# Attention written out instead of a loop over its middle pairs, and one PSUM bank of first scores with three of second scores

## What was changed

The loop over pairs 2 to 13 is gone: all 16 pairs are written out on each engine, and waits compare with constants. The register counts and the marks that followed waits (`pass_wait`) go with it. The four banks of scores are divided anew: first scores have one bank, so that a unit waits for the unit just before it to be taken, and second scores rotate over three, so that most items wait for the item three before.

```diff
+SCORE_BANK = [0, 1, 2] * 5 + [1]
+
+
+def items_since(j):
+
+    return next(back for back in range(1, ITEMS + 1) if SCORE_BANK[j - back] == SCORE_BANK[j])
...
         first_bank, second_bank, att_bank, shared_bank = bank[0:2], bank[2:4], bank[4:6], bank[6:8]
+        fine_bank, score_bank = bank[0], bank[1:4]
...
-        def over_pairs(eng, emit, count=None, per_turn=0):
-
-            for i in (0, 1):
-                emit(i, Step())
-            with eng.Fori(0, 6) as turn:
-                if count:
-                    count.enter(turn, per_turn)
-                for i in (2, 3):
-                    emit(i, Step(turn * 2))
-            if count:
-                count.leave(6)
-            for i in (14, 15):
-                emit(i, Step())
+        def over_pairs(emit):
+
+            for i in range(PAIRS):
+                emit(i, plain)
...
-                                   second_bank[j % 2][:, :].rearrange("p (u w) -> p u w", u=2)[:, :, 0:width],
+                                   score_bank[SCORE_BANK[j]][:, :].rearrange("p (u w) -> p u w", u=2)[:, :, 0:width],
                                    ACT.Exp).then_inc(exp_done, 1)
...
-                step.wait(pe, max_taken, UNITS * n + unit - 1, 2 * UNITS)
+                step.wait(pe, max_taken, UNITS * n + unit)
...
-                        last = nc.tensor.matmul(first_bank[unit % 2][blk * WINDOW:(blk + 1) * WINDOW, k * BAND:(k + 1) * BAND],
+                        last = nc.tensor.matmul(fine_bank[blk * WINDOW:(blk + 1) * WINDOW, k * BAND:(k + 1) * BAND],
...
-                step.wait(pe, exp_done, ITEMS * n + j - 1, 2 * ITEMS)
+                step.wait(pe, exp_done, ITEMS * n + j - items_since(j) + 1)
                 for u in range(2):
                     h = 2 * heads + u
-                    last = nc.tensor.matmul(second_bank[j % 2][:, u * 256:u * 256 + width],
+                    last = nc.tensor.matmul(score_bank[SCORE_BANK[j]][:, u * 256:u * 256 + width],
```

More of the change, by code:

```diff
@@ L123, with wait @@
 SHARED = shared_bank_order()
-SHARED_PER_PAIR = 16
 class Step:
[L130 to L139, removed]
+    def wait(self, eng, sem, at):
+        if at > 0:
+            eng.wait_ge(sem, at)
+plain = Step()
 class Count:
     def __init__(self, eng, sem):
-        self.eng, self.sem, self.n, self.extra = eng, sem, 0, None
+        self.eng, self.sem, self.n = eng, sem, 0
     def link(self, ins):
@@ L151, in link @@
         self.n += 1
-        self.eng.wait_ge(self.sem, self.n if self.extra is None else self.extra + self.n)
+        self.eng.wait_ge(self.sem, self.n)
     def mark(self, ins):
@@ L160, in settle @@
         self.eng.wait_ge(self.sem, self.n)
[L162 to L167, removed]
 def build(nc, x, wq, bq, wk, bk, wv, bv, wo, bo, wr, wgu, wdn, wg, wu, wd, cst, mask_q, mask_k, tok, out):
@@ L279, in build @@
         blank_made, blanks_stored = sem("blank_made"), sem("blanks_stored")
-        prepared, waits_passed = sem("prepared"), sem("waits_passed")
+        prepared = sem("prepared")
         stats_done, moments_done, rstd_done = sem("stats_done"), sem("moments_done"), sem("rstd_done")
@@ L322, in wait_last @@
             for b, at in last.items():
-                step.wait(eng, sems[b], at, SHARED_PER_PAIR // 2)
+                step.wait(eng, sems[b], at)
         def shared_wait_out(eng, uses, step):
@@ L359, in over_sorted @@
                 emit(s)
-        def pass_wait(eng):
-            eng.sem_inc(waits_passed, 1)
         def wait_count(eng, s, value):
@@ L383, in load_xnT @@
                     shared_wait_out(sp, [("up", i - 2, 1)], step)
-                    pass_wait(sp)
-                src = xnT_dram[i] if step.ahead is None else xnT_dram[bass.ds(step.ahead + i, 1), :, :].rearrange("a p n -> (a p) n")
+                src = xnT_dram[i]
                 sp.dma_start(xnT[i % 2][:, :], src).then_inc(xnT_loaded[i % 2], 16)
@@ L390, in stack_parts @@
                 i, half = n // 2, (n % 2) * SEQ
-                step.wait(sp, parts_made, 2 * i + 2, 2)
-                pass_wait(sp)
+                step.wait(sp, parts_made, 2 * i + 2)
                 if n >= SLOTS:
-                    step.wait(sp, second_out, ITEMS * (n - SLOTS + 1), 2 * ITEMS)
-                    pass_wait(sp)
+                    step.wait(sp, second_out, ITEMS * (n - SLOTS + 1))
                 for row, q_part, k_part in zip(PART_ROWS, Q_PARTS, K_PARTS):
-                    both = parts_of(n // 2 if step.ahead is None else 1)[:, q_part:3 + k_part + 1:3 + k_part - q_part, half:half + SEQ]
+                    both = parts_of(n // 2)[:, q_part:3 + k_part + 1:3 + k_part - q_part, half:half + SEQ]
                     sp.dma_start(stack[n % SLOTS][row, :, :, :].rearrange("p h c n -> p (h c n)"), both).then_inc(stack_loaded[n % SLOTS], 16)
@@ L405, in store_rest @@
             def store_rest(i, step):
[L407 to L415, removed]
+                step.wait(sp, bo_added, i + 1)
+                sp.dma_start(out_by_chunk[i], x_res[:, i * PT:i * PT + PT, :]).then_inc(out_stored, 16)
             for i in (0, 1):
@@ L440, in pair @@
                     stack_max(2 * i + 3, step)
-            over_pairs(sp, pair)
+            over_pairs(pair)
             sp.wait_ge(second_out, ITEMS * (BATCHES - 1))
@@ L487, in _ @@
                 nc.gpsimd.tensor_copy(send[:, g, :, 0:D], x_res[:, g * PT:g * PT + PT, :]).then_inc(send_made, 1)
-            plain = Step()
             def scatter(g):
@@ L586, in take_xnT @@
                 if c in (2, 3):
-                    wait_last(act, shared_out, [("q", c - 2, 0), ("k", c - 2, 0)], Step())
+                    wait_last(act, shared_out, [("q", c - 2, 0), ("k", c - 2, 0)], plain)
                 act.activation(chunkT[c % 2], turn_bank[c % 2][:, :], ACT.Copy).then_inc(xnT_done, 1)
@@ L600, in take_qk @@
                 if what == "q":
-                    step.wait(act, parts_made, 2 * i, 2)
+                    step.wait(act, parts_made, 2 * i)
                     if i >= 2:
                         for n in (2 * i - 2, 2 * i - 1):
-                            step.wait(act, stack_loaded[n % SLOTS], 96 * (n // SLOTS + 1), 48)
+                            step.wait(act, stack_loaded[n % SLOTS], 96 * (n // SLOTS + 1))
                 full, part, scale, bias = (q32, 0, DH**-0.5, bqs) if what == "q" else (k32, 3, 1.0, bk_sb)
-                act.activation(parts_of(i if step.ahead is None else 1)[:, part, :], shared_bank[b][:, :], ACT.Identity, bias=bias[:, :], scale=scale)
+                act.activation(parts_of(i)[:, part, :], shared_bank[b][:, :], ACT.Identity, bias=bias[:, :], scale=scale)
                 act.activation(full[:, :], shared_bank[b][:, :], ACT.Identity, bias=bias[:, :], scale=scale).then_inc(shared_used[b], 1)
@@ L611, in take_max @@
                 b = shared_wait_out(act, [("max", n, 0)], step)
-                step.wait(act, max_loaded, 16 * n, 32)
+                step.wait(act, max_loaded, 16 * n)
                 act.activation(maxT[:, :], shared_bank[b][0:3 * HEADS, 0:SEQ // 2].bitcast(BF16), ACT.Copy).then_inc(shared_used[b], 1)
             def take_att(n, step):
-                step.wait(act, att_added, QUADS * (n + 1), 2 * QUADS)
+                step.wait(act, att_added, QUADS * (n + 1))
                 wait_last(act, shared_out, [("turn", n - 1, 0)], step)
@@ L637, in batch @@
                     width = K_ITEM[item(j)[1]][2]
-                    step.wait(act, second_out, ITEMS * n + j + 1, 2 * ITEMS)
-                    step.wait(act, att_added, QUADS * n + j // 2 - 1, 2 * QUADS)
+                    step.wait(act, second_out, ITEMS * n + j + 1)
+                    step.wait(act, att_added, QUADS * n + j // 2 - 1)
                     act.activation(probs[:, j % 4, :, 0:width],
-                                   second_bank[j % 2][:, :].rearrange("p (u w) -> p u w", u=2)[:, :, 0:width],
+                                   score_bank[SCORE_BANK[j]][:, :].rearrange("p (u w) -> p u w", u=2)[:, :, 0:width],
                                    ACT.Exp).then_inc(exp_done, 1)
@@ L685, in pair @@
                 batch(2 * i + 1, i, step)
-            over_pairs(act, pair)
+            over_pairs(pair)
             take_att(BATCHES - 1, plain)
@@ L742, in project_first @@
             def project_first(what, i):
-                b = shared_open(pe, (what, i, 0), Step())
+                b = shared_open(pe, (what, i, 0), plain)
                 nc.tensor.matmul(shared_bank[b][:, :], (wq_sb if what == "q" else wk_sb)[:, :], chunkT[i][:, :],
@@ L748, in project @@
                 b = shared_open(pe, (what, i, 0), step)
-                step.wait(pe, xnT_loaded[i % 2], 16 * (i // 2 + 1), 8)
+                step.wait(pe, xnT_loaded[i % 2], 16 * (i // 2 + 1))
                 nc.tensor.matmul(shared_bank[b][:, :], (wq_sb if what == "q" else wk_sb)[:, :], xnT[i % 2][:, :],
@@ L768, in first_scores @@
                 if unit == 0:
```

(42 more changed lines are left out.)

## The computation

```python
xn = layernorm(x)
# attention: 16 heads of 8, a query sees itself and the 31 keys before it
scores = where(allowed, Q @ K.T / sqrt(8), -inf)
att = softmax(scores) @ V @ Wo.T + bo
# feed-forward: one of 16 experts for each token, and a shared one for all
expert = one_hot(argmax(xn @ wr.T)) * sigmoid(xn @ wr.T)
routed = (up * silu(gate)) @ down[e]          # gate, up = (score * xn) @ gate_up[e]
shared = silu(xn @ wg.T) * (xn @ wu.T) @ wd.T
out = x + att + routed + shared
```

## The kernel as it stood

| | |
|---|---|
| median of 3 runs | 747.2 us (745.56 to 748.89) |
| the profiled execution | 750.24 us, span 748.4 us |
| busy: PE, DVE, ACT, POOL | 624.5, 395.9, 388.8, 311.4 us |
| mean granted clock of PE | 0.909 of full speed |
| attention stage (first to last second scores on PE) | 88 to 579 us |
| 461 to 491 us (a turn of the loop begins): PE busy, granted clock | 23.82 of 30 us, 0.89 |
| 500 to 530 us (inside a turn): PE busy, granted clock | 28.61 of 30 us, 1.00 |

### Profiler output for the unedited kernel

One profiled execution on the slowest core, in us unless ns is written; L12 is line 12 of the kernel. 1 busy time (PEld: TensorE's weight loads), 2 busy tenths in 40 slices (PEclk: granted clock), 3 DMA queues, 4 the chain that ended last, 5 costly groups with the idle time before them and its releaser, 6 DMA issues.

```text
span 748.4 us, 24847 instructions
## 1 busy us (share of the span) xinstructions
PE 624.5 (83%) x9044; PEld 410.1 (55%) x9044; DVE 395.9 (53%) x1000; ACT 388.8 (52%) x1042; POOL 311.4 (42%) x351
## 2 busy tenths in 40 slices
PE   3768869889769996995997799699999899999970
PEld 2657526556446655563664566455755566665540
DVE  4671667966436552662645366355641366665540
ACT  3665244556436563663654466366557355555530
POOL 4653000148704241450523123043030388888885
PEclk9855679999889998997999899899999899999995
DMA  9553288255552643545264243433513155555530
GB/s 257 170 127 114 57 185 191 50 108 110 151 108 66 120 119 60 135 107 107 73 128 111 44 101 72 93 67 75 102 41 74 20 72 73 71 67 70 70 38 0
DMA packets 113457, 71.23 MB, mean 95 GB/s; under 512 B 9728, under 2 KB 106624, under 8 KB 113344
## 3 DMA queue, kind: packets, MB, share of 16 engines
q1 hardware_dynamic: 82512, 43.69, 27.9%
q0 software_dynamic: 15696, 15.10, 12.0%
q10 hardware_dynamic: 15136, 10.78, 5.5%
HBM read 21.26 MB, written 23.36 MB: 60 GB/s over the span
## 4 chain that ended last, share of the span: by engine, by line
PE 48%; issue 9%; DMA 9%; DVE 5%; POOL 3%; ACT 2%; SPq 2%; POOLq 0%; ACTq 0%; DVEq 0%
PE bank L811 8%; PE bank L790 8%; PE bank L763 7%; PE bank L959 6%; DMA stack<-parts 4%; DMA out<-stack 4%; PE bank L841 3%; PE bank L777 3%; PE bank L948 3%; POOL out L550 3%; SPq L398 2%; PE bank L838 2%; PE bank L756 2%; PE bank L941 1%; DVE neg_max L1117 1%
## 5 line engine op out<-in xcount | busy, mean ns | idle before, releaser
L640 ACT ACTIVATE probs<-bank 128x320 f32<-128x320 f32 (+1 forms) x512 | 194.6, 411 | 180.2 <-PE bank L790 175.1
L790 PE MATMUL bank<-stack 123*128 123x160 bf16 (+1 forms) x1024 | 137.0, 234 | 49.8 <-issue 32.4
L520 POOL TENSOR_TENSOR x_res<-x_res,bo_sb 128x512 f32<-128x512 f32 x16 | 21.3, 1329 | 327.4 <-DVE x_res L1148 327.4
L790 PEld LDWEIGHTS bank<-stack 123*128 123x128 bf16 x1024 | 78.5, 100 | 144.0 <-issue 80.5
L1117 DVE TENSOR_REDUCE neg_max<-bank 128x8 f32<-128x512 f32 x128 | 87.6, 688 | 109.8 <-PE bank L777 106.6
L550 POOL DMA_INDIRECT out<-stack x80 | 124.5, 1556 | 27.1 <-issue 17.1
L811 PE MATMUL bank<-probs,v_sb 128*18 128x160 f32 (+1 forms) x2048 | 116.9, 300 | 3.6 <-issue 3.5
L959 PE MATMUL bank<-gu_sb,stack 128*128 x160 | 82.8, 600 | 0.2 <-ACT stack L696 0.2
L512 POOL DMA_INDIRECT sorted_keep<-send,slot x64 | 67.1, 1049 | 27.5 <-issue 14.6
L777 PE MATMUL bank<-stack 120*32 120x64 bf16 x4096 | 62.6, 201 | 1.9 <-issue 1.1
L777 PEld LDWEIGHTS bank<-stack 120*32 120x32 bf16 x4096 | 59.5, 101 | 6.7 <-issue 1.6
(11 more groups left out here) (131 smaller groups left out, 1005.9 us busy)
## 6 DMA issues: line engine op xcount, KB each, us to landing
stack<-parts SPq DMA_DIRECT2D x180, 128.0 KB
sorted_keep<-blank ACTq DMA_DIRECT2D x10, 528.0 KB, 8.2
stack<-sorted_keep SPq DMA_DIRECT2D x80, 66.0 KB, 2.0
x_res<-in_x SPq DMA_DIRECT2D x16, 256.0 KB, 5.0
xnT_keep<-dn_sb ACTq DMA_DIRECT2D x16, 256.0 KB, 3.3
xnT<-xnT_keep SPq DMA_DIRECT2D x16, 256.0 KB
gu_sb<-in_wgu POOLq DMA_DIRECT2D x16, 256.0 KB
out<-x_res SPq DMA_DIRECT2D x15, 256.0 KB, 6.2
```

What stands on the lines that cost most here:

```text
L640: act.activation(probs[:, j % 4, :, 0:width], second_bank[j % 2][:, :].rearrange("p (u w) -> p u w", u=2)[:, :, 0:width], ACT.Exp).then_in ...
L790: last = nc.tensor.matmul(second_bank[j % 2][:, u * 256:u * 256 + width], stack[n % SLOTS][0:ROWS_K, h, 1, k0:k0 + P], stack[n % SLOTS][0: ...
```

## Forecast, written ahead of the run

Attention was taken as bound by PE, which stands still at the loop's turns. Stops, clock, third bank, units ahead of attention and late reductions summed as 747 - 32 - 10 - 3 + 4 + 4 = 710 us, range 699 to 727 us.

## Timing with the edit

The edit saved 4.4% of the run time.

| | before | after |
|---|---|---|
| median | 746.99 us (4 runs) | 713.88 us (712.01 to 716.84, 4 runs) |
| ratio to before | | 0.9559 (95% interval 0.952 to 0.9598) |
| span of the profiled execution, mean granted clock | 748.4 us, 0.909 | 710.2 us, 0.924 |
| before attention; attention; after it (in that profile) | 88.1; 490.8; 169.5 us | 92.9; 449.7; 167.6 us |
| PE busy in attention, granted clock | 422.49 us, 0.94 | 414.66 us, 0.97 |

33 us were gained, 4.4%. The span fell by 38.2 us, more than the medians did, because the profiled execution before (750.24 us) lay above its median and the one after (712.01 us) was the fastest of its four. By stage, attention gave 41.1 us and the stage behind it 1.9 us; the stage ahead of it took 4.8 us more.

The account below looks back on a forecast made before the run.

Parts of the forecast that it names:

- five jumps back on PE: At the loop's turns in attention: PE's five stops, up to 7.80 us each, vanish once written out; minus 32 us.
- The share of the clock: Just after each stop in attention: PE runs at a lowered clock, some 2 us lost per stop; minus 10 us.
- The bank of first scores: Each unit waits for DVE's 0.69 us reduction of the last: plus 4 us ahead of attention, plus 4 us in 30 batches.
- late reductions: In 30 batches, DVE's other work makes its reduction of first scores late at times; plus 4 us.
- third bank of second scores: In attention: shortens only PE's wait for ACT's probabilities, 9.7 us in 380 us; minus 3 us.
- PE waiting out the whole reduction at each unit: DVE late at nearly all 128 units, 0.69 us each: 88 us, kernel about 790 us; chance of slower 0.03.
- Transfers that the stops had hidden: Lesser adverse form: transfers of the stacks become the limit, leaving 725 us; no chance of its own given.

## Review

### Why the prediction was right, and where it was off

The change replaced a loop over twelve of sixteen pairs by written-out code, and moved one of two PSUM banks from first scores to second scores. The forecast was 710 us from 747; 713.88 us were measured.

**The main cause: five jumps back on PE.** The forecast was that PE stands still at each turn of the loop for no wait that the profile shows, 32.4 us in five stops, and that about 2 us of slow clock follow each: minus 42 us together. This held. With the pairs written out and the banks left alone the kernel took 705.39 us against 748.99 us, minus 43.6 us; attention was shorter by 35.6 us of PE's idle time and 8.2 us of its busy time. Whose stop it is, the profile of before didn't say; written out on PE alone, with the others still looping, the kernel took 706.98 us against 751.18 us, and with only PE looping 747.4 us. That it is the jump and not the waits on computed values shows in the loop of three turns of four pairs: 725.13 us, two stops in place of five, 8.0 us less for each jump saved. The share of the clock is seen around a stop, here the one from 343.0 to 350.8 us (windows of the kernel before; the granted clock is the third figure from the end):

```profile
343.00:346.00 3.00, 0.00 (x1) 0.10 (x1) 0.16 (x1) 0.27 (x1) 0.00 (x0) 1.00 0.47 146
346.50:356.00 9.50, 5.20 (x96) 4.17 (x96) 1.87 (x4) 2.02 (x5) 0.00 (x0) 0.50 0.39 63
350.00:360.00 10.00, 9.20 (x200) 7.76 (x200) 4.55 (x11) 4.16 (x11) 0.00 (x0) 0.68 0.16 29
```

and the timeline there, where a group of four matmuls of second scores takes 0.69 us, then 0.60, and at 370.78 us 0.44:

```profile
350.80 0.69 PE L790 MATMUL bank<-stack 123*128 123x160 bf16 x4 [7.80 <-issue]
...
356.00 0.60 PE L790 MATMUL bank<-stack 123*128 123x160 bf16 x4
...
370.78 0.44 PE L790 MATMUL bank<-stack 123*128 123x160 bf16 x4
```

The clock stayed full while PE stood idle from 343 to 346 us, was at its lower level, 0.50 or 1.2 GHz, from 346.5 us, still inside the stop, until 356 us, and full again from 357 us. So PE worked some 5 us at the lower clock; 0.68 is a mixture of the full 2.4 GHz and the lower 1.2 GHz within these 10 us. The mean over attention rose from 0.94 to 0.98 with the stops gone and the banks left alone.

The Trainium skill, page "Runtime: NRT & Kernel Launch", section "Instruction fetch mechanics", says that instructions are prefetched in sequence only, and that "a taken branch whose target isn't in the current 2-page window forces a DMA fetch of the target page before execution can continue". The trace agrees with it as far as it shows: the stop comes at the jump, on the engine that jumps, with nothing waited for, and two instruction packets of 16 KB move in the 8 us around it, one in the 8 us ahead. The queue of the stretch from 343 to 351 us and of the whole spans before and after:

```profile
q8 instruction: 2, 0.03, 1.8%
```

```profile
q8 instruction: 89, 1.46, 0.8%
```

```profile
q8 instruction: 74, 1.21, 0.7%
```

Written-out code, more of it in memory, moves fewer instruction bytes in this queue than the loop did. How many follows PE's loop alone: 89 packets in all three kernels in which PE takes six turns, whatever the banks and the other engines did, 80 with three turns of four pairs, and 74 in all four with PE written out. That is three packets more for each jump back of PE.

Their times fit as well. In the stop above, the queue moves one packet between 343.2 and 344.3 us and one between 347.7 and 349.2 us, and none between them or from the second until PE goes on:

```profile
q8 instruction: 1, 0.02, 5.4%
```

```profile
q8 instruction: 1, 0.02, 5.9%
```

PE loads a single tile of weights at 345.85 us, 1.6 us behind the first packet, and goes on at 350.80 us, 1.6 us behind the second. In all 17 stops of the four kernels that have them, 5.67 to 9.89 us long, PE goes on 1.2 to 1.7 us after such a packet has landed. So the length of a stop goes with the arrival of PE's code. No run changed the packets by themselves: that PE waits for them fits every stop, but it is argued from these times and counts, and not shown by an experiment.

**The bank of first scores: a term forecast somewhat low.** The forecast took plus 4 us ahead of attention, where the units follow one another, and plus 4 us for late reductions within it, against minus 3 us for the third bank of second scores: plus 5 us. Ahead of attention it held: attention began at 92.9 us instead of 88.1 (88.3 with the pairs written out and the banks left alone). For the whole of the bank change, the changed kernel stands 8.5 us above the one written out with the banks left alone (713.88 and 705.39 us, measured beside different runs of before; by the ratios it is 0.0137 of 749 us, 10 us, give or take 4.5 when the two intervals are put together), and the same change within the loop cost 6.9 us, give or take 2.4. So the term was forecast at 5 us and measured at 7 to 10 by the medians; by the spans of single profiled executions it is 6.4 and 5.5 us. It was forecast low by some us, and the noise is nearly as large. The single bank alone, with two banks for second scores, cost 11.7 us by the medians and 7.0 us by the spans, against 8 forecast. In the profiles most of it lies ahead of attention, 4.6 us in the changed kernel and 5.5 us with the single bank alone; attention itself grew by 2.7 us (forecast: 4 minus 3) and by 1.0 us (forecast: 4), so the profiles do not show that late reductions cost clearly more there than forecast. Where the rest of the difference in the medians lies stays open.

Late reductions do occur in attention. The place is here, in the changed kernel, where DVE's products of the shared expert come before the reduction and the next unit of first scores has to wait:

```profile
298.30 0.69 DVE L1132 SCALAR_TENSOR_TENSOR hT<-gated,bank 128x512 f32<-128x512 f32 x1
...
299.81 0.69 DVE L1088 TENSOR_REDUCE neg_max<-bank 128x8 f32<-128x512 f32 x1 [0.83 <-remote]
...
300.56 0.74 PE L751 MATMUL bank<-stack 120*32 120x64 bf16 x32 [0.96 <-DVE neg_max L1088]
```

Six stops of 0.93 to 0.96 us stand in this place of six pairs in a row, between 241 and 385 us (the profile puts two of them down to "issue"). The products are only part of the delay: behind them DVE stands idle for another 0.83 us (0.80 to 0.83 us in each of the six places), put down to "remote"; what it waits for there is not known.

**The third bank.** Forecast at minus 3 us, because PE would wait less for ACT's probabilities. Between the changed kernel and the one with a single bank of first scores and two of second scores, the medians differ by 3.2 us, with intervals that overlap, and the spans by 0.6 us. From 180 to 560 us PE's wait went from 9.7 us before to 9.2 us only, but its long piece was never a matter of banks: ACT itself was held up by transfers. From 215 to 480 us, clear of that piece, it is 1.9 us with three banks and 5.5 us with two (3.8 us with two banks of each kind). So the wait did shorten by about what was forecast; the gain in the kernel's time is not shown.

**What was feared.** PE waiting out the whole reduction at each unit (about 790 us) didn't come: such waits add up to 5.5 us between 180 and 560 us, or to 7.6 us with three more before first scores that the profile puts down to "issue". Transfers that the stops had hidden did become a wait, but a small one: ACT waited for the reads of the split projections 8.5 us before, 11.1 us after and 13.8 us with the pairs written out and the banks left alone, from 180 to 540 us.

### What to carry to other kernels

Where a long loop body on PE is bound by PE, look at the first instruction after each jump back: here a jump cost 8.0 to 8.7 us, over a quarter of the 28.2 us that a pair takes in the changed kernel, and it can be cut by longer turns (two jumps instead of five gave 23.9 us) or by writing out the one engine that sets the pace, the others keeping their loop. A change that bundles two ideas should be timed in parts: here the second half took back 7 to 10 us by the medians of the 43.6 that the first half gave. Before taking a buffer from one producer for another, compare not only the mean interval with the consumer's time but also what else that consumer has to do just ahead of it.

### What the runs showed that was not expected

- Twice the body did not make a stop longer in proportion: 8.46 and 5.67 us with turns of four pairs, 5.81 to 7.80 us with turns of two.
- A stop has two parts. In the kernel before PE loads one tile of weights 3.18 us into the idle time and then waits another 4.86 us. In the five stops of this kernel the first part is always 3.14 to 3.18 us long and the second 2.88 to 4.86 us, and each part ends 1.3 to 1.8 us behind a packet of the instruction queue.

```profile
345.85 0.10 PEld L790 LDWEIGHTS bank<-stack 123*128 123x128 bf16 x1 [3.18 <-issue]
...
350.80 0.37 PEld L790 LDWEIGHTS bank<-stack 123*128 123x128 bf16 x3 [4.86 <-issue]
```

- The loops of the three other engines cost hardly anything, 3.8 us by the medians with an interval that nearly reaches zero (0.9901 to 0.9996).
